# A transformer layer on eight cores: a weight stream in bursts of five with a third slot, and one wait less between head groups

## The edit

The stream items are issued five at a time ahead of each of the last group's eight query blocks instead of one at every second key tile. The staging buffer stg2f has three slots instead of two. The three x tiles become one tensor on the other side of SBUF, so the first two x loads no longer start with the stream but wait for its last two transposes, and the load of the router weights waits for these too. `qkv_free` becomes None: the projections of a head group no longer wait for the last zT write of the group before. The wait of phase 3's first normalization for the last cast, and of the third x tile for the last zT write, are dropped.

```diff
-        stg2f = esB.enter_context(nc.sbuf_tensor("stg2f", [128, 2, 1024], F32, side="right"))
+        stg2f = esB.enter_context(nc.sbuf_tensor("stg2f", [128, 3, 1024], F32, side="right"))
...
-        xt01 = es.enter_context(nc.sbuf_tensor("xt01", [128, 2, D], F32))
...
-        xt2 = es.enter_context(nc.sbuf_tensor("xt2", [128, D], F32, side="right"))
+        xt = es.enter_context(nc.sbuf_tensor("xt", [128, 3, D], F32, side="right"))
...
-            sl = k % 2
+            sl = k % 3
...
-            wld = [cast_tag[k - 2]] if k >= 2 else []
+            wld = [cast_tag[k - 3]] if k >= 3 else []
...
                 for j in range(NJ):
+                    if hg == 7:
+                        for _ in range(5):
+                            emit_stream_item()
...
                     for mc in range(nmc):
-                        if hg == 7 and mc % 2 == 0 and stream_k[0] < 40:
-                            if stream_k[0] == 0:
-                                for stq in range(2):
-                                    early_x[stq] = em.op(
-                                        "gpsimd", lambda g, stq=stq: g.dma_start(
-                                            out=xt01[:, stq, :],
-                                            in_=x_d[stq*128:(stq+1)*128, :]),
-                                        inc="dG", waits=[("T", last_xnT_use)])
-                            emit_stream_item()
...
-            qkv_free = ("V", last_zT_write)
+            qkv_free = None
...
+        early_x = {}
+        for stq in range(2):
+            early_x[stq] = em.op("gpsimd", lambda g, stq=stq: g.dma_start(
+                out=xt[:, stq, :], in_=x_d[stq*128:(stq+1)*128, :]),
+                inc="dG", waits=[tag_B_free, xbar_tag[46], xbar_tag[47]])
+
         wr_dt = em.op("gpsimd", lambda g: g.dma_start(
             out=wr_stg[:], in_=wr_d), inc="dG",
-            waits=[("V", last_zT_write)])
+            waits=[xbar_tag[46], xbar_tag[47]])
...
-        p3_region = [("T", ttw), cast_tag[47]]
+        p3_region = [("T", ttw)]
...
-        xt_free[2] = zt_ready
```

More of the change, by code:

```diff
@@ L319, in build_program @@
         fbB = es.enter_context(nc.sbuf_tensor("fbB", [128, 4, D], BF16))
-        xt01 = es.enter_context(nc.sbuf_tensor("xt01", [128, 2, D], F32))
         faT = es.enter_context(nc.sbuf_tensor("faT", [128, 4, DC, 128], BF16, side="right"))
         wrT = es.enter_context(nc.sbuf_tensor("wrT", [128, DC, NE], BF16, side="right"))
-        xt2 = es.enter_context(nc.sbuf_tensor("xt2", [128, D], F32, side="right"))
+        xt = es.enter_context(nc.sbuf_tensor("xt", [128, 3, D], F32, side="right"))
         esS = contextlib.ExitStack()
         wr_stg = esS.enter_context(nc.sbuf_tensor("wr_stg", [8, 2048], BF16, side="right"))
[L327 to L330, removed]
         sc_box = [0]
-        early_x = {}
         stream_k = [0]
@@ L663, in emit_attn_T @@
                     attn_dma[st] = em.op("gpsimd", lambda g, st=st, sl=sl: g.dma_start(
-                        out=XT(sl), in_=x_d[st*128:(st+1)*128, :]),
+                        out=xt[:, sl, :], in_=x_d[st*128:(st+1)*128, :]),
                         inc="dG", waits=wx)
@@ L684, in emit_attn_evacs @@
                 ev = em.op("vector", lambda v, sl=sl, dmc=dmc, b=b:
-                           v.tensor_tensor(XT(sl, dmc*512, (dmc+1)*512),
+                           v.tensor_tensor(xt[:, sl, dmc*512:(dmc+1)*512],
                                            ps[b][:, 0:512],
-                                           XT(sl, dmc*512, (dmc+1)*512),
+                                           xt[:, sl, dmc*512:(dmc+1)*512],
                                            op=ALU.add),
@@ L706, in emit_front @@
                 x1_ready = x1_ready + [g_bf_free]
-            atag = emit_ln(XT(sl), st, g_bf[:], x1_ready,
+            atag = emit_ln(xt[:, sl, :], st, g_bf[:], x1_ready,
                            extra_out_wait=g_bf_free)
@@ L809, in emit_back @@
                     out=out_d[st*128:(st+1)*128, dmc*512:(dmc+1)*512],
-                    in_=XT(sl, dmc*512, (dmc+1)*512)),
+                    in_=xt[:, sl, dmc*512:(dmc+1)*512]),
                     inc="dO", waits=[("V", yev)])
```

## The computation

```python
x = x + attn(layernorm(x), W_Q, W_K, W_V, W_O)      # 16 heads of 128, causal, 2048 x 2048
x = x + ffn(layernorm(x), A, B, Wr, br)

# ffn: one of 8 experts for each token
probs = softmax(x_flat @ Wr.T + br)
expert_idx, expert_weight = argmax(probs), max(probs)
h = einsum('nd,erd->ner', x_flat, A)                # rank 64
y = einsum('ner,eor->neo', h, B) / 64
out = y[expert_idx] * expert_weight
```

## The kernel as it stood

| what | value |
|---|---|
| time before, fastest and slowest of 2 runs | 2070.25 us, 2269.79 us |
| the profiled execution's own time | 2073.04 us |
| its span, slowest of 8 cores (all: 2029.0 to 2071.4 us) | 2071.4 us |
| busy: PE, DVE, ACT, POOL | 1561.0, 671.9, 582.3, 248.4 us |
| the chain that ended last: PE, DMA, DVE, ACT | 50%, 24%, 9%, 7% |
| stg2b's DMA transposes, issue to landing, median | 5.3 us |
| x tile into xt, issue to landing, median | 6.4 us |

### One profiled run, no edit

One profiled execution on the slowest core, in us unless ns is written; L12 is line 12 of the kernel. 1 busy time (PEld: TensorE's weight loads), 2 busy tenths in 40 slices (PEclk: granted clock), 3 DMA queues, 4 the chain that ended last, 5 costly groups with the idle time before them and its releaser, 6 DMA issues.

```text
span 2071.4 us, 23004 instructions; the slowest of 8 cores (2029.0 to 2071.4 us)
## 1 busy us (share of the span) xinstructions
PE 1561.0 (75%) x7888; PEld 741.1 (36%) x7888; DVE 671.9 (32%) x1041; ACT 582.3 (28%) x818; POOL 248.4 (12%) x421
## 2 busy tenths in 40 slices
PE   0009788988988988988988988955516878877783
PEld 0004533633633633633633633621103333333331
DVE  3221142242242242242242242234322343434433
ACT  5340071071071072072062062023201222222221
POOL 0000030030030021021021020022210100011000
PEclk9999999999999999999999999977658999999997
DMA  8877812411411511411511410069973333332331
GB/s 209 155 161 95 87 26 29 74 21 31 72 21 28 75 21 23 80 21 21 82 21 21 82 21 11 1 167 208 188 142 68 90 78 92 97 102 73 91 92 51
DMA packets 263073, 156.73 MB, mean 76 GB/s; under 512 B 228648, under 2 KB 245032, under 8 KB 258864
## 3 DMA queue, kind: packets, MB, share of 16 engines
q1 hardware_dynamic: 217232, 54.55, 16.9%
q0 software_dynamic: 17888, 71.35, 15.3%
q10 hardware_dynamic: 27840, 29.36, 5.8%
HBM read 109.12 MB, written 16.78 MB: 61 GB/s over the span
## 4 chain that ended last, share of the span: by engine, by line
PE 50%; DMA 24%; DVE 9%; ACT 7%; issue 6%; POOL 3%; DVEq 0%; POOLq 0%; ACTq 0%; SPq 0%
PE ps L446 20%; PE ps L466 9%; PE ps L558 6%; DMA xnT<-xn_bf 6%; PE ps L565 5%; DMA stg2f<-wo 4%; DMA gT<-g_bf 4%; PE ps L796 3%; POOL expSm L535 3%; DMA wqkvT<-wstg 3%; ACT expS L524 3%; PE ps L498 3%; PE ps L672 2%; DMA stg2f<-fb 2%; DVE xt L685 2%
## 5 line engine op out<-in xcount | busy, mean ns | idle before, releaser
L524 ACT ACTIVATE expS<-ps,negC 128x512 bf16<-128x512 f32 x640 | 394.7, 688 | 879.6 <-PE ps L498 787.2
L446 PE MATMUL ps<-xnT,wqkvT 128*128 128x512 bf16 x2048 | 463.0, 390 | 191.2 <-DMA wqkvT<-wstg 159.8
L446 PEld LDWEIGHTS ps<-xnT,wqkvT 128*128 128x128 bf16 x2048 | 204.5, 100 | 449.2 <-issue 220.7
L576 DVE RECIPROCAL rse<-ps 128x512 f32<-128x512 f32 x64 | 214.8, 3356 | 269.4 <-PE ps L565 269.4
L672 PE MATMUL ps<-woT,zT 128*128 128x512 bf16 x1024 | 226.0, 382 | 21.9 <-DVE xt L685 21.9
L466 PE MATMUL ps<-wqkvT,xnT 128*128 128x256 bf16 x2048 | 224.9, 273 | 0.0
L498 PE MATMUL ps<-qT,kT 128*128 128x512 bf16 x640 | 223.3, 397 | 0.2
L466 PEld LDWEIGHTS ps<-wqkvT,xnT 128*128 128x128 bf16 x2048 | 200.4, 98 | 24.9
L535 POOL TENSOR_SCALAR_AFFINE_SELECT expSm<-expS 128x512 bf16<-128x512 bf16 x256 | 155.0, 614 | 428.7 <-ACT expS L524 410.6
L558 PE MATMUL ps<-expS,vtm 128*128 128x512 bf16 x384 | 151.8, 395 | 50.5 <-ACT expS L524 50.4
L558 PE MATMUL ps<-expSm,vtm 128*128 128x512 bf16 x256 | 103.2, 403 | 111.9 <-POOL expSm L535 108.6
(11 more groups left out here) (71 smaller groups left out, 792.6 us busy)
## 6 DMA issues: line engine op xcount, KB each, us to landing
xstage<-x ACTq DMA_DIRECT2D x16, 1024.0 KB, 7.5
xt<-x POOLq DMA_DIRECT2D x16, 1024.0 KB, 6.4
out<-xt POOLq DMA_DIRECT2D x64, 256.0 KB, 2.6
wstg<-wq POOLq DMA_DIRECT2D x16, 512.0 KB, 5.3
wstg<-wk POOLq DMA_DIRECT2D x16, 512.0 KB, 7.5
wstg<-wv POOLq DMA_DIRECT2D x16, 512.0 KB, 7.6
stg2f<-wo ACTq DMA_DIRECT2D x16, 512.0 KB, 5.5
stg2f<-wo POOLq DMA_DIRECT2D x16, 512.0 KB, 5.9
```

The lines of the kernel that those rows point to most:

```text
L446: tn.matmul(ps[b][:, 0:512], wqkvT[:, mi, h2, dc, :], xnT[:, dc, j*512:(j+1)*512], start=(dc == 0), stop=(dc == DC-1)),
L524: s.activation(expS[:, esl, :], ps[bS][:, 0:512], AF.Exp, scale=INVSQ, bias=negC[:]),
L576: rt = em.op("vector", lambda v, bSE=bSE: v.reciprocal(rse[:], ps[bSE][:, 0:512]), inc="V", waits=wrt)
```

## Timing with the edit

Faster: a run takes 1.8% less time than it did.

The kernel after the change takes 2031.01 us in the median, against 2069.55 us for the kernel before beside it. The ratio is 0.9822 with a 95% interval of 0.9792 to 0.9852, so 1.5 to 2.1% of the time is gone. The ratios here leave out executions in which one die ran disturbed, the medians do not. The profiled execution took 2040.46 us.

What follows compares the result with a forecast made beforehand. The prediction took the DMA stream, not the attention, to bound the last group's stretch, and TensorE to wait at head-group boundaries. It summed 2070 - 31 + 0 = 2039 us and predicted 2040 us, range 2014 to 2070.

Steps and rivals of the forecast that it cites:

- The term that was mis-sized: Head-group boundaries: TensorE's 31.3 us in 7 waits for the attention's last division go, nearly all 31 us back.
- The prediction's other step: Head-group boundaries: freed projections need only released banks; first eviction comes after 16 matmuls, when VectorE has nearly finished dividing.
- the second place: Last attention group with the weight stream, 1353 to 1541: gain and added tail cancel, 0 plus or minus 15 us.
- 20 to 30 us off the stream: End of the weight stream: third staging slot, bursts, moved x loads and three early items together save 20 to 30 us.
- new tail: Last cast to TensorE's first transpose, hidden before: a transpose, two x loads and the router-weight load, some 23 us.
- the missing share of DMA time: Last group's stream: DMA share 0.87; third slot and bursts can only fill the missing 0.13, about 24 us.
- The other side: Last group: bursts stall exponentials 5 us in each of 8 blocks, 23 us tail added whole, ending near 2090 us.

## Afterwards

### Why the prediction was right, and where its sum was not

The time, 2031.0 us beside 2069.6 us, lies in the forecast range of 2014 to 2070 us, and the direction was right; whether the gain is just under 2% or just over it the interval (1.5 to 2.1%) leaves open. The main cause of the measured gain is the one dropped wait, `qkv_free`, of a head group's projections for the last product of the attention before: with that line alone changed the kernel took 2011.9 us beside 2059.7 us, and the stage from the first projection to the first cast of the weight stream was shorter by 50.7 us in the mean of the cores, as with the whole change. That the total came as near as it did (2040 us forecast) is in part luck: this stage gave 20 us more than forecast, and the stream with its tail, forecast at nothing, cost 9 us in the whole change (10 us off the stream, 19 us more of tail).

*The term that was mis-sized.* The prediction put this wait at 31 us, the sum of its 7 waits of 4.47 us, and expected "nearly all of the 31 us back". The stage gave back 50.7 us. The waits were there and went, all 31.3 us. What the term left out is what TensorE does after a gap. The weight loads behind one of the waits, in the timeline of the kernel before (start us, us), come twice as far apart as later:

```profile
1110.39 0.15 PEld L446 LDWEIGHTS ps<-xnT,wqkvT 128*128 128x128 bf16 x1 [0.28 <-issue]
1110.82 0.15 PEld L446 LDWEIGHTS ps<-xnT,wqkvT 128*128 128x128 bf16 x1 [0.28 <-issue]
1111.25 0.15 PEld L446 LDWEIGHTS ps<-xnT,wqkvT 128*128 128x128 bf16 x1 [0.28 <-issue]
```

A matmul follows the one before it by 0.43 us there and by 0.216 us later (VectorE's evictions later on are 3.45 us apart, one for 16 matmuls). The granted clock is 0.52 of full speed in the first 6 us behind that wait, the lower level of 1.2 GHz, and 1.00 in the next 6 us, the upper of 2.4 GHz; ahead of the wait TensorE had been idle for 4.47 us. Not every wait costs as much: behind the seven of this core 5 to 13 matmuls started at the slow pace. Over the kernel this made the projections busy for 463.0 us, against 444.7 us after the change: 18 us more. With the wait kept, but filled with matmuls that nobody reads, the projections on the same core were busy for 444.8 us and the stage was 16.9 us shorter. So the slow matmuls came from the idleness and not from the weights, the DMAs or VectorE at the boundary. 31.3 us of waits and 17 to 18 us of slow matmuls make 48 to 50 of the 50.7 us.

The Trainium skill, on the page "TensorE: Matmul & The Clock Gate", in Part 1, says of this clock that "the default state is throttled, and activity releases the throttle". The trace agrees: 0.52 behind the idle gap, 1.00 behind the filled one. By the same part of that page of the Trainium skill, a matmul of 512 columns starts 426.7 ns behind the one before it in the cold state and 215.7 ns in the warm one; the rows above have 0.43 and 0.216 us.

*The eviction behind it.* The prediction's other step held, that the freed projections meet no other obstacle: VectorE is nearly done with its division when it has to empty the bank of the first 16 matmuls. The timeline of the kernel after has at a boundary, on TensorE:

```profile
1197.02 0.38 PE L552 MATMUL ps<-expSm,onesq 128*128 128x512 bf16 x1
1197.23 7.93 PE L439 MATMUL ps<-xnT,wqkvT 128*128 128x512 bf16 x36
```

and on VectorE:

```profile
1197.57 3.36 DVE L563 RECIPROCAL rse<-ps 128x512 f32<-128x512 f32 x1 [7.91 <-PE ps L552]
1201.03 0.69 DVE L572 TENSOR_TENSOR zT<-ps,rse 128x512 bf16<-128x512 f32 x1
1201.64 0.68 DVE L447 CAST qT<-ps 128x512 bf16<-128x512 f32 x1
```

TensorE goes on without a break while VectorE divides; the first eviction ends at 1202.3, before the third chain of 16 needs that bank at about 1204.1 (1197.23 and two times 3.45 us).

*The stream.* The prediction called the second place, the last group's attention with the weight stream, a wash of 0 plus or minus 15 us: 20 to 30 us off the stream, and 23 us of new tail between the stream's last cast and the transposes of the router weights. With the stream part alone, the wait being kept, the ratio was 1.0023 (0.9991 to 1.0056), 4.7 us slower and not to be told from none. Both terms were somewhat too large. The stretch from the first to the last cast shortened by 10 us in the whole change and by 15 us alone (means of the cores); on the slowest core it did not shorten at all, though the DMA share went from 0.90 to 0.95. The forecast saw the gain in the missing share of DMA time. What the third slot and the earlier loads did was to move the wait: on that core the casts waited 56.4 us for the loads of the output weights before and 9.6 us after, but 26.5 us before and 76.4 us after for transposes that had yet to empty the two slots behind the cast. How much of the 10 to 15 us is the third slot, and how much the two x loads taken out of the stream's head, was not tried, and neither was a third slot behind the cast. The tail was 18.7 us longer, not 23. The transfers in it ran behind the end of the stream and were shorter: 3.1 us for the last transpose against 5.3, 5.0 us for an x tile against 6.2, and 2.3 us for the router weights against 5.4. That the tail is the place of the x loads was shown: with the router weights ahead of them in the queue it shrank from 18.9 to 7.4 us, and the kernel took 2005.5 us beside 2059.7 us.

*The other side.* The forecast's way to a slower time was that each block's exponentials stall behind the burst. Its terms, 40 us of stalls and the 23 us of tail on top of 2039 us, add up to 2102 us and not to the 2090 us that it names. The stalls are there: TensorE waited 105.7 us for exponentials, against 50.4 us, with one wait of 23.1 us. But it waited 40 us less for the masks, and with the stream part alone, where the wait for exponentials was 98.7 us on the slowest core, the stretch of the casts was still 15 us shorter; that the DMA and not TensorE sets the end of this stretch is argued from this and from the DMA share, not tried.

What is not settled: the stage ahead of the first projection and the one behind the router's transposes were 5 and 8 us longer in the profiled execution of the kernel after, in code that is the same apart from buffer addresses and, in the second, two dropped waits. With the stream part alone they were 1 and 2 us longer, and cores of one kernel differ by more.

### What to carry to other kernels

A wait on TensorE is priced as its length and what follows it: look at the granted clock in the microseconds behind it and count the matmuls there. Here 7 waits of 4.47 us cost 7.2 us each (50.7 / 7). A bundle of changes is best taken apart line by line: one line held all of the gain, and the rest, with an extra buffer and a new order of issue, shifted 15 us out of the stretch with the stream into a serial tail. An extra slot ahead of one step of a pipeline can move the wait to the next step: look at what the step behind the new slot waits for. Where transfers are moved behind a stage, put the one that the next engine waits for first: here the order of three DMAs made 11.5 us.

### What was not expected of the hardware

TensorE ran the matmuls behind a wait faster when it had done useless work in the wait than when it had rested: 140 matmuls that nobody reads, set into 31 us of waits, shortened the stage by 16.9 us. And a higher DMA share went with less throughput: 0.95 with 166 GB/s and slower landings, 0.90 with 183 GB/s, in the same stage on the same core (by these figures the stretch after moved 35.7 MB and the one before 39.1, since two x tiles of 1 MB each and two early items left it). In the mean of the eight cores the share was 0.945 with 176 GB/s, against 0.89 with 184 GB/s before. Why was not tried: the tiles that left were plain loads, so the transposes are a larger part of what stayed.
